# Empty instructions ahead of three passes on TensorE, which move where each pass's loop lies in the 256-instruction blocks

### What does this kernel compute?

```python
y = relu(conv(gn(x), Wff, P))
flat_y = pad(y).reshape(B, -1)            # 32 x 10368
flat_x = gn(x).reshape(B, -1)             # 32 x 8192
def step(fy, _):                          # 5 times
    r = flat_x - fy @ W_exp.T             # W_exp: 8192 x 10368 float32
    e = sqrt(sum(r * r))
    grad = -(r / e) @ W_exp
    return (fy - LR * grad, e)
flat_y, _ = scan(step, flat_y, None, length=5)
opt = flat_y.reshape(B, C_OUT, HP, HP)[:, :, P:-P, P:-P]
return x + opt + conv(gn(x), Wbyp, 0)
```

### What was edited?

`FILL` has one entry for each pass. Ahead of a pass's first step TensorE executes `2 * FILL[p]` waits for a semaphore value that was reached long before; nothing else is changed. What follows in TensorE's program lies that much later.

```diff
+FILL = [122, 0, 138, 0, 138]
...
             for p in range(PASSES):
                 S = p * STEPS
+
+                for _ in range(2 * FILL[p]):
+                    pe.wait_ge(consts, 1)
                 first_step(p)
                 step(S + 1, 1, 1, 0, loads_before(p, 0), first=True)
                 step(S + 2, None, 0, 1)
                 step(S + 3, 0, 1, None, loads_before(p, 1))
                 with pe.Fori(1, SLABS // 2 - 1) as i:
```

### Where does the old version spend its time?

One profiled execution on the slowest core, in us unless ns is written; L12 is line 12 of the kernel. 1 busy time (PEld: TensorE's weight loads), 2 busy tenths in 40 slices (PEclk: granted clock), 3 DMA queues, 4 the chain that ended last, 5 costly groups with the idle time before them and its releaser, 6 DMA issues.

```text
span 4556.1 us, 187783 instructions
## 1 busy us (share of the span) xinstructions
PE 4168.4 (91%) x87698; PEld 2160.7 (47%) x87698; DVE 3820.3 (84%) x2473; ACT 207.4 (5%) x656; POOL 6.6 (0%) x14
## 2 busy tenths in 40 slices
PE   4999998988888889989999998999999989999998
PEld 2454544444434444444455554444555544455554
DVE  5898888878777678888889888888889978899997
ACT  0000000000000000000000000000000000000000
POOL 0000000000000000000000000000000000000000
PEclk9999999999999999999999999999999999999999
DMA  8899998858778788839999995799999948999997
GB/s 294 362 410 378 403 374 366 366 217 336 323 319 353 318 364 357 368 147 397 391 406 413 410 411 237 323 393 400 401 410 410 411 201 353 400 409 411 410 411 292
DMA packets 164520, 1634.93 MB, mean 359 GB/s; under 512 B 20304, under 2 KB 32944, under 8 KB 33968
## 3 DMA queue, kind: packets, MB, share of 16 engines
q1 hardware_dynamic: 147072, 1616.97, 86.3%
q10 hardware_dynamic: 17200, 13.98, 1.3%
HBM read 1626.40 MB, written 4.47 MB: 358 GB/s over the span
## 4 chain that ended last, share of the span: by engine, by line
PE 79%; DMA 10%; DVE 5%; issue 4%; ACT 1%; SPq 0%; POOL 0%; DVEq 0%; ACTq 0%; POOLq 0%
PE bank L557 33%; PE bank L522 31%; PE bank L571 11%; DMA slab<-w_pieces 9%; DVE wT L398 4%; PE bank L544 3%; ACT y_sb L327 1%; DMA slab<-w_last 1%; DVE fT L455 0%; DVE wT L444 0%; PE bank L499 0%; PE bank L534 0%; SPq L215 0%; DVE sT L418 0%; DMA slab<-f_scratch 0%
## 5 line engine op out<-in xcount | busy, mean ns | idle before, releaser
L398 DVE STREAM_TRANSPOSE wT<-slab 128x1536 f32<-128x1536 f32 (+1 forms) x2150 | 3658.4, 1753 | 409.6 <-PE bank L522 214.2
L522 PE MATMUL bank<-wT,fT 128*32 128x192 f32 (+1 forms) x34830 | 1823.0, 331 | 176.3 <-issue 65.6
L522 PEld LDWEIGHTS bank<-wT,fT 128*32 128x32 f32 x34830 | 1060.6, 110 | 1230.1 <-DVE wT L398 504.3
L557 PE MATMUL bank<-slab,sT 32*32 32x512 f32 x40960 | 1561.5, 606 | 39.2 <-issue 35.4
L557 PEld LDWEIGHTS bank<-slab,sT 32*32 32x32 f32 x40960 | 536.7, 103 | 680.9 <-issue 615.7
L571 PE MATMUL bank<-slab,sT 64*64 64x256 f32 (+1 forms) x10240 | 717.5, 398 | 3.0 <-issue 2.9
L571 PEld LDWEIGHTS bank<-slab,sT 64*64 64x64 f32 x10240 | 417.6, 132 | 216.1 <-issue 138.1
L418 DVE STREAM_TRANSPOSE sT<-bank 128x384 f32<-128x384 f32 (+1 forms) x215 | 123.0, 572 | 229.8 <-PE bank L544 229.4
L544 PE MATMUL bank<-y_sb,fold_to 128*128 128x192 f32 (+1 forms) x860 | 196.3, 351 | 98.5 <-ACT y_sb L327 98.5
L327 ACT ACTIVATE y_sb<-bank 128x192 f32<-128x192 f32 (+1 forms) x215 | 70.7, 329 | 3843.4 <-PE bank L534 3843.4
L544 PEld LDWEIGHTS bank<-y_sb,fold_to 128*128 128x128 f32 x860 | 133.3, 189 | 179.2 <-ACT y_sb L327 179.2
(11 more groups left out here) (48 smaller groups left out, 59.0 us busy)
## 6 DMA issues: line engine op xcount, KB each, us to landing
slab<-w_pieces SPq DMA_DIRECT2D x808, 1536.0 KB, 12.8
slab<-w_last SPq DMA_DIRECT2D x202, 1632.0 KB, 15.7
x_rows<-xn_scratch ACTq DMA_DIRECT2D x202, 24.0 KB, 5.5
slab<-w_kept SPq DMA_DIRECT2D x4, 1024.0 KB, 25.8
slab<-xn_scratch ACTq DMA_DIRECT2D x3, 1024.0 KB, 12.5
f_scratch<-slab ACTq DMA_DIRECT2D x16, 81.0 KB, 1.9
slab<-f_scratch ACTq DMA_DIRECT2D x4, 324.0 KB, 5.5
slab<-w_kept_last SPq DMA_DIRECT2D x1, 1088.0 KB, 30.8
```

The lines of the kernel that those rows point to most:

```text
L398: nc.vector.transpose(to, of).then_inc(t_ready, 1)
L522: done = nc.tensor.matmul(y[k * B:(k + 1) * B], fT[:, block * B:(block + 1) * B], turned[:, i * rows:(i + 1) * rows], start=(block < QUADS ...
L557: last = nc.tensor.matmul(g_bank[q][n * B:(n + 1) * B, :], sT[rows, at:at + B], piece_of(b, n)[rows, x * BANK:(x + 1) * BANK], start=first ...
```

### How long did it take before?

| what | value |
|---|---|
| time, median of 3 | 4548.84 us (4542.61 to 4573.32) |
| the profiled execution: its own time, its span | 4557.88 us, 4556.1 us |
| mean granted TensorE clock | 0.981 |
| PE busy (matmuls) | 4168.4 us, 91% |
| DVE busy | 3820.3 us, 84% |
| HBM | 358 GB/s over the span |
| queue q8, kind "instruction" | 238 packets, 3.90 MB |

### What did the forecast say?

The prediction took loop steps as bound by TensorE or the slab's transfer, at nearly the same pace. From 4549 us, less 126 (pass 2) and 15 (pass 1), plus 6 (fills), it forecast 4414 us, range 4390 to 4465.

### Did it help?

Faster: a run takes 3.9% less time than it did.

The change makes the kernel 3.9% faster: the median is 4381.38 us (4375.36 to 4386.38, 4 runs) against 4556.62 us for the kernel before (4542.61 to 4573.32, 4 runs, the three above among them). The ratio is 0.9613, with a 95% interval of 0.9575 to 0.9652.

What follows compares the result with a forecast made beforehand.

Steps and rivals of the forecast that it cites:

- Pass 2, forecast 126 us less: Pass 2 would fall to the length of pass 3, 988 - 862 = 126 us less.
- The reading of waits for nothing: TensorE's unexplained 78.4 us of waits near pass 2's loop head were read as instructions not fetched at the jump back.
- The round's length of about 1660 instructions: One loop round was estimated at about 1660 TensorE instructions, touching seven or eight blocks of 256 depending on where it begins.
- the limit near 130: A round beginning before about instruction 130 of a block touches seven blocks, otherwise eight.
- two waits for one instruction: In the fills, two waits were taken to become one instruction, which would put every loop below 130.
- Pass 1, forecast 15 us less: Pass 1 takes 893 us against 862, including its slow start; 15 us of that was expected to go.
- The fills ahead of passes 3 and 5, forecast 6 us in all: Each fill was expected to add 3 us beyond about 2.5 us hidden in TensorE's waits for VectorE at the pass's head.
- The sum: The forecast total: 4549 - 126 - 15 + 6 = 4414 us.
- The way to the other side: If the fill's instruction count is wrong, two clean passes turn bad at 126 us each: 4675 us; slower by over 1%: 0.04.

### Why was the prediction right in its direction and mechanism, and missed the range?

The main cause: in the kernel before, the loops of passes 1 and 2 began at instruction 143 and 200 of a block of 256, so that a round (one trip through the hardware loop, 1658 instructions) touched eight blocks. At 4 and at 10 of the 18 jumps back the instructions were no longer there and were fetched again: the branch took about 6 us instead of 0.21, and the round 50 to 53 us instead of 38.9. The change moves these loops to 9 and 66; by the count of instructions a round touches seven blocks up to 134 (the nearest places tried are 123, clean, and 143, bad), and no round is bad. Pass 2 fell from 988.3 to 852.0 us, pass 1 from 968.1 to 920.1, and instruction packets fell from 238 to 113.

The packets show how much is fetched again. A clean loop brings about 6 in a whole pass; the bad loops brought 42 with 4 bad rounds, 87 with 9, 96 with 10 and 168 with 18, which is nine packets more for each bad round every time. So a bad round brings in all of its eight blocks again and one more, and not the head alone; TensorE stands still mainly at the head and at the next block.

That the gain comes from the place, and from nothing else that empty instructions do, was shown from four sides. With whole blocks of 256 empties ahead of passes 1, 3 and 5, which leave every place as it was, the kernel took 4613.4 us, 1.7% more than the kernel before (4550.5 us beside it), with the same 4 and 10 bad rounds. With the first fill alone, passes 4 and 5 came to lie at about 180 and 237, and the kernel took 4725.0 us. With 57 empties ahead of pass 1 alone, pass 2 became clean and the bad loops were those of passes 1 and 5, at 200 and 172 (one run). With the same 57 empties and 24 matmuls left out of each round, so that it has 96 instructions fewer, the loop that began at 200 was clean: 5 packets instead of 87 (one run).

The Trainium skill, page "Runtime: NRT & Kernel Launch", section "Instruction fetch mechanics", says that TensorE's instruction memory holds 2048 instructions, is refilled in blocks of 256 first in, first out, and is prefetched in sequence. The runs here agree with a memory of that size: a loop of seven blocks runs clean, one of eight does not. That eight don't fit although the memory holds eight would follow if one more is fetched ahead each round, and the nine packets of a bad round fit that; no run here tests it by itself. The same section says that a jump whose target lies outside a window of two pages stalls. The clean loops here jump back over 1658 instructions, more than six blocks, in every round, in 0.21 us and with 6 packets in the loop of a whole pass; for TensorE the measurement decides against that sentence.

Point by point:

- Pass 2, forecast 126 us less: right, 136 us. The reading of waits for nothing as instructions that were not there when the loop jumped back was right too.
- The round's length of about 1660 instructions, the limit near 130 up to which it touches seven blocks, the heads of passes 1 and 2 near 140 and 200, and two waits for one instruction: right (1658, 134, 143, 200, and 398 more instructions executed). All loops came to lie early.
- Pass 1, forecast 15 us less: this is the step that failed, it was 48 us. The prediction set the pass's 893 us against the 862 of pass 3 and kept half of the difference for a slow start. It didn't count the bad rounds. There were four over 45 us, of 50.4, 49.6, 51.5 and 50.5 us against 38.9, which is 46.4 us. The comparison was wrong at the other end too: a clean pass 1 takes 848 us from its start, 14 less than pass 3 did. About 10 of these are in the loop, 750 us in pass 3 of the kernel before against 740 in the clean pass 1; the other 4 lie outside it, where pass 3 also waits for the update of fT.
- The fills ahead of passes 3 and 5, forecast 6 us in all, 3 over for each behind a free 2.5: mis-sized, but offset. That is 5.5 us for 138 empty instructions, with no row behind it; TensorE stands for 14.46 and 14.45 us where it had waited 0.40, as the timeline of the kernel after shows at the head of pass 3:

```profile
1775.45 0.93 PE L620 MATMUL bank<-wT,fold 32*32 32x288 f32 x16
1790.84 5.35 PE L525 MATMUL bank<-wT,fT 128*32 128x192 f32 x64 [14.46 <-issue]
1796.61 1.55 PE L525 MATMUL bank<-wT,fT 128*32 128x192 f32 x32 [0.41 <-DVE fT L458]
```

  Some of it comes back, as the next two parts of the step run without most of their waits of about 2.5 us, and transfers get ahead for the first rounds. Pass 3 without its fill took 853.3 us in the run with the first fill alone, so the fill costs 9.3 us net. Against the kernel before, whose clean passes had up to seven rounds of 40 to 41 us in them, passes 3 to 5 together changed by 0.7 - 5.9 + 6.9 = +1.7 us.
- The sum: 136 + 48 - 2 = 182 us in the two traces, against a forecast of 135. Of the missing 47 us, 33 are pass 1, 10 pass 2 and 4 the fills. The two medians are 175 us apart. The time of 4381 us lies 9 us below the range. With 48 for pass 1 the forecast's own sum would be 4381 us too; that it would meet the median so closely is chance, as the other 14 us would still be missing, and the forecast started from 4549 us, 9 less than the profiled execution of the kernel before.
- The way to the other side, clean passes pushed into the bad place, is real: it is what the fill of 122 ahead of pass 1 does alone, and there it costs 121 and 237 us in two passes. The change avoids it by the fills ahead of passes 3 and 5. They gain nothing against the kernel before; they keep passes 4 and 5 from being lost, 4725.0 against 4381.4 us.

What stays open: why a loop that touches eight blocks misses at only 4 of 18 jumps back at place 143, in 9 or 10 at 172 to 200 (mostly every other round), and in all 18 at 237. In the runs it grows with the number of instructions that the round reaches into the eighth block (9, 38 to 66, 103), but no run shows by what step. Nor was it tried why passes 3 to 5 of the kernel before began with more rounds at the pace of transfers than the unfilled passes after.

### What carries over to other kernels?

Where one pass of several with equal work is longer and TensorE waits there for nothing that the profile shows, right behind a jump back, look at the loop's own branch (0.21 us here when clean, about 6 when not) and compare the instruction packets inside the loops: 6 for a clean loop, 42 to 168 for a bad one. Count the round, weight loads and matmuls separately, and see how many blocks of 256 it touches; for TensorE in this kernel seven was free, and with eight each bad round cost 11 to 14 us on average. Any edit ahead of a loop moves it, so a change of some other kind can gain or lose over 100 us in a pass by that alone. A fill of a whole block is the control for what the empties do by themselves. A shorter round needs no fill; here that was shown only by leaving work out.

### What was not expected of the hardware?

- A bad round fetches nine blocks of instructions again (9 packets between 589 and 639 us of the kernel before), though TensorE stands still mainly at the first two.
- A missed head costs about twice the stall that is seen. With a stall of 5.17 us the round grew by 10.7 us: the granted clock was 0.55 in the 6 us behind it, and 64 matmuls took 5.16 us instead of 2.35. In the loop with all 18 rounds behind a jump bad (first fill alone, pass 5), the mean granted clock was 0.88 and the HBM rate 309 GB/s, against 1.00 and 409 in a clean one.
- An empty instruction isn't free. A fill of 138 makes a gap of 14.46 us and one of 256 a gap of 27.30 us, so about 105 ns for each, (27.30 - 14.46) / 118 = 109 ns by the difference.
- By where they put the code behind them, instructions that the profile doesn't count as work can set 8% of the time: the kernels with one fill of 122 and with all three differ by 276 empty instructions and by 344 us.
